# Transposing the centred tokens into PSUM bank 7 and adding them on VectorE, with a reordered set-up and hand-over, in a post-norm attention and local-attention kernel

**Profile.** How to read it: one execution, slowest core, us unless ns; L and a number is a source line. 1 busy time by engine, 2 the same in 40 slices (tenths; PEclk the granted TensorE clock), 3 DMA queues, 4 the chain that set the end, 5 groups by cost and what they waited for, 6 DMA issues and landing times.

```text
span 965.2 us, 21746 instructions
## 1 busy us (share of the span) xinstructions
PE 868.4 (90%) x8575; PEld 702.1 (73%) x8575; DVE 703.1 (73%) x1082; ACT 608.8 (63%) x1341; POOL 554.0 (57%) x304
## 2 busy tenths in 40 slices
PE   4799999996999999999879996999999999789872
PEld 3687778774788888888766765888888888656551
DVE  5356666667799999999724559899999999325775
ACT  1244343443688888888747755888888887656550
POOL 3515343556577677767505568677766776126664
PEclk9699999999899999999989999999999999979996
DMA  7200100001122212211100001211222111100001
GB/s 245 55 1 22 33 23 1 22 1 34 24 46 46 46 35 46 47 39 38 39 1 12 12 1 45 47 41 40 47 45 47 35 35 35 23 1 1 22 22 43
DMA packets 29054, 33.77 MB, mean 35 GB/s; under 512 B 6514, under 2 KB 17692, under 8 KB 28700
## 3 DMA queue, kind: packets, MB, share of 16 engines
q1 hardware_dynamic: 27068, 29.91, 12.9%
q10 hardware_dynamic: 1888, 2.49, 0.8%
HBM read 9.05 MB, written 2.10 MB: 12 GB/s over the span
## 4 chain that ended last, share of the span: by engine, by line
PE 75%; DVE 8%; POOL 6%; issue 4%; ACT 4%; SPq 2%; DMA 0%; POOLq 0%; ACTq 0%; DVEq 0%
PE ps L1347 7%; PE ps L1468 7%; PE ps L1434 6%; PE ps L1414 6%; PE ps L1371 6%; PE ps L1338 5%; PE ps L1339 4%; PE ps L1340 4%; PE ps L1398 3%; PE ps L1694 3%; PE ps L1690 3%; PE ps L1691 2%; PE ps L1365 2%; SPq L303 2%; PE ps L825 2%
## 5 line engine op out<-in xcount | busy, mean ns | idle before, releaser
L1174 POOL TENSOR_TENSOR qkr<-rc,rs 128x1024 f32<-128x1024 f32 x64 | 152.2, 2378 | 119.2 <-DVE qkn L1292 117.5
L1176 POOL TENSOR_TENSOR rn<-ss,mhalf 128x16 f32<-128x16 f32 x64 | 186.3, 2911 | 27.9 <-DVE ss L1314 27.2
L1201 ACT ACTIVATE prb<-ps,nmx 128x128 f32<-128x128 f32 x512 | 138.7, 390 | 1.0 <-DVE nmx L1263 0.9
L1193 ACT ACTIVATE pT<-ps 128x512 f32<-128x512 f32 x128 | 77.9, 608 | 68.4 <-PE ps L1347 68.4
L1278 DVE TENSOR_TENSOR rc<-ps,tcos 128x1024 f32<-128x1024 f32 x64 | 78.3, 1224 | 29.6 <-PE ps L1340 29.4
L1338 PE MATMUL ps<-wqkv_main,hT_rest 128*128 128x512 f32 x192 | 88.5, 461 | 4.1 <-ACT sq L1233 4.1
L1263 DVE TENSOR_REDUCE nmx<-ps 128x4 f32<-128x512 f32 x128 | 82.2, 683 | 11.4 <-PE ps L1371 11.4
L1292 DVE TENSOR_TENSOR qkn<-qkr,rn 128x1024 f32<-128x1024 f32 x64 | 84.6, 1322 | 5.9 <-POOL rn L1176 5.8
L1347 PE MATMUL ps<-ident,prb 128*128 128x128 f32 x512 | 84.2, 288 | 2.4 <-ACT oT L1215 1.4
L1468 PEld LDWEIGHTS ps<-VA,pT 128*64 128x64 f32 x1024 | 65.6, 139 | 23.3 <-issue 22.8
L1284 DVE TENSOR_TENSOR rs<-ps,tsin 128x512 f32<-128x512 f32 x128 | 81.8, 680 | 0.0
(11 more groups left out here) (199 smaller groups left out, 2249.0 us busy)
## 6 DMA issues: line engine op xcount, KB each, us to landing
VA<-VB SPq DMA_DIRECT2D x128, 130.0 KB, 2.3
hT<-XS SPq DMA_DIRECT2D x32, 128.0 KB, 2.3
out<-VB SPq DMA_DIRECT2D x8, 256.0 KB, 2.3
XS<-in_L_ffn_wqkv SPq DMA_DIRECT2D x2, 768.0 KB, 4.3
xin<-in_L_attn_x SPq DMA_DIRECT2D x3, 512.0 KB, 4.0
rel_q<-in_c_rel ACTq DMA_DIRECT2D x1, 1024.0 KB, 7.5
XS<-in_c_rot SPq DMA_DIRECT2D x1, 1024.0 KB
w<-in_L_ffn_w SPq DMA_DIRECT2D x2, 341.0 KB
```

The costliest lines, as they stand in the source:

```text
L1174: nc.gpsimd.tensor_tensor(qkr[:], rc[:], rs[:], ALU.add).then_inc(add_r, 1)
L1176: nc.gpsimd.tensor_tensor(rn16[:, j % 2, :], ss16[:, j % 2, :], mhalf[:], ALU.pow).then_inc(rn_r, 1)
L1201: last = nc.scalar.activation(prb[:, j % 2, k, :], ps[:, BS + f, h * P:(h + 1) * P], ACT.Exp, bias=nmx[:, k:k + 1])
```

**Old kernel.**

- median of 3 runs: 971.96 us (965.32 to 972.93)
- the profiled execution: 967.07 us, of which the profile's span 965.2 us
- busy: TensorE, VectorE, ScalarE, GpSimd: 868.4, 703.1, 608.8, 554.0 us
- mean granted TensorE clock: 0.964

**Task.**

```python
# L0_attn_x: (4, 1024, 128); DEPTH 2, HEADS 8, DIM_HEAD 64, WINDOW 64
x_tilde = x * rsqrt(mean(square(x), -1) + 1e-06) * g_ln
q, k, v = x_tilde @ W_q / tau, x_tilde @ W_k, x_tilde @ W_v
scores = (q + xl_u) @ k.T + rel_shift((q + xl_v) @ (sinusoid_embs(T, D) @ W_r).T)   # causal
wv = softmax(scores) @ v * silu(x_tilde @ W_g)
x = layernorm(x + wv @ W_o)

def layer(x):                                   # twice, over shift_token(x)
    q, k, v = split(shift_token(x) @ wqkv)      # 8 heads
    q, k = rotary_xpos(l2norm(q) * qs, l2norm(k) * ksc)
    x = x + local_attention(q, k, v) @ wo
    h = layernorm(shift_token(x)) * lg + lb
    a, g = split(h @ w1 + b1)
    return x + (a * gelu(g)) @ w2 + b2
x = layernorm(x + layer(layer(x)))
```

**Modification.** All semaphores start from 0 rather than 1, so that no engine raises them first. The loads are regrouped: those that the hidden biases need (feed-forward `w1`, norm vectors, `b1`) come first, on their own semaphore, both layers in one transfer. In the set-up, the rounding of the key table moves from GpSimd to ScalarE, and VectorE folds the maps ahead of the mean square and takes the token means after the heads. GpSimd's weight splits of layer 1 move to earlier batches. The centred tokens are kept whole in f32; TensorE transposes them into bank 7, ScalarE copies them to `xcT`, and VectorE adds them to the output product; ScalarE then only squares. In the last batch, GpSimd's `rstd(1, B - 1)` comes before `fill(-2)`. The core of the diff:

```diff
-FIRST = 1
+FIRST = 0
...
-        xc_main = sb("xc_main", [P, NT, D], F32R, sa)
-        with ExitStack() as whole:
-            xc = sb("xc", [P, NT, D], stack=whole)
-        xc_rest = sb("xc_rest", [P, NT, D], F32R, sa)
+        xcT = sb("xcT", [P, T], stack=sa)
+        xc = sb("xc", [P, NT, D], stack=sa)
...
-        later_loads = [(centre[:], a["c_centre"]), (rot, a["c_rot"]), (wqkv, a["L0_ffn_wqkv"][0])]
+        m3 = HCH[2][1]
+        bias = a["L0_ffn_b1"]
+        hidden_loads = [
+            (w1[:], a["L0_ffn_w1"].rearrange("l d n -> d l n")),
+            (lnv[:, :, 0:1], a["L0_ffn_ln_g"].rearrange("l (p o) -> p l o", o=1)),
+            (lnv[:, :, 1:2], a["L0_ffn_ln_b"].rearrange("l (p o) -> p l o", o=1)),
+        ]
+        for g in range(2):
+            hidden_loads += [
+                *((b1c[:, l, 3 * g:3 * g + 2], bias[l][g * HID:g * HID + 2 * P].rearrange("(c p) -> p c", p=P)) for l in range(L)),
+                (b1c[0:m3, :, 3 * g + 2:3 * g + 3], bias[:, g * HID + 2 * P:(g + 1) * HID].rearrange("l (p o) -> p l o", o=1)),
+            ]
+        later_loads = [
+            (rot, a["c_rot"]), (wqkv, a["L0_ffn_wqkv"][0]),
+            (qks[:, :, 0, :], a["L0_ffn_q_scale"].partition_broadcast(P)),
+            (qks[:, :, 1, :], a["L0_ffn_k_scale"].partition_broadcast(P)),
+            (b2[:].unsqueeze(2), a["L0_ffn_b2"].rearrange("l (p o) -> p l o", o=1)),
+            (centre[:], a["c_centre"]),
+        ]
         for l in range(L):
             later_loads += [
-                (w1[:, l, :], a["L0_ffn_w1"][l]),
-                (lnv[:, l, 0:1], col(a["L0_ffn_ln_g"][l])), (lnv[:, l, 1:2], col(a["L0_ffn_ln_b"][l])),
-                (qks[:, l, 0, :], a["L0_ffn_q_scale"][l].partition_broadcast(P)),
-                (qks[:, l, 1, :], a["L0_ffn_k_scale"][l].partition_broadcast(P)),
+                (w2[:, l, 0:2, :], a["L0_ffn_w2"][l][0:2 * P, :].rearrange("(c p) d -> p c d", p=P)),
+                (w2[0:m3, l, 2, :], a["L0_ffn_w2"][l][2 * P:HID, :]),
                 (wo[:, l], a["L0_ffn_wo"][l].rearrange("(m p) n -> p m n", p=P)),
-                (b2[:, l:l + 1], col(a["L0_ffn_b2"][l])),
             ]
-            for c, (o, m) in enumerate(HCH):
-                later_loads += [
-                    (w2[0:m, l, c, :], a["L0_ffn_w2"][l][o:o + m, :]),
-                    (b1c[0:m, l, c:c + 1], col(a["L0_ffn_b1"][l][o:o + m])),
-                    (b1c[0:m, l, 3 + c:4 + c], col(a["L0_ffn_b1"][l][HID + o:HID + o + m])),
-                ]
-
-        seeded = list(loop_semaphores.values())
-        share = len(seeded) // 3
+
         with nc.Block() as block:
             @block.sync
             def _(sp):
@@ -245,33 +250,21 @@
             def _(act):
                 act.dma_start(xin[:].unsqueeze(1), x_dram[:, 0:1]).then_inc(x_in, 16)
 
-            @block.tensor
-            def _(pe):
-                for s in seeded[0:share]:
-                    pe.sem_inc(s, FIRST)
-
-            @block.vector
-            def _(dve):
-                for s in seeded[share:2 * share]:
-                    dve.sem_inc(s, FIRST)
-
             @block.gpsimd
             def _(pool):
                 nc.gpsimd.memset(XS[:, 0:B, 0:1], 0.0).then_inc(s_init, 1)
                 nc.gpsimd.memset(mhalf[:], -0.5).then_inc(s_init, 1)
                 nc.gpsimd.memset(mean1[:], 1.0 / P).then_inc(s_init, 1)
-                for s in seeded[2 * share:]:
-                    pool.sem_inc(s, FIRST)
...
+                for dst, src in hidden_loads:
+                    sp.dma_start(dst, src, allow_slow_non_contiguous=True).then_inc(s_hidden, 16)
                 for dst, src in later_loads:
-                    sp.dma_start(dst, src).then_inc(s_load2, 16)
+                    sp.dma_start(dst, src, allow_slow_non_contiguous=True).then_inc(s_load2, 16)
...
                 def centred_tokens(b):
                     pool.wait_ge(mean_r, FIRST + 1 + b)
-                    pool.wait_ge(res_mm, FIRST + b * NC)
+                    pool.wait_ge(xc_mm, FIRST + b * NC)
                     nc.gpsimd.tensor_tensor(xc[:], xin[:], xmn[:, 1, :].unsqueeze(2).to_broadcast([P, NT, D]),
                                             ALU.subtract).then_inc(xcf_r, 1)
-                    pool.wait_ge(xcf_r, FIRST + 1 + b)
-                    nc.gpsimd.tensor_copy(xc_main[:], xc[:]).then_inc(xcm_r, 1)
-                    pool.wait_ge(xcm_r, FIRST + 1 + b)
-                    nc.gpsimd.tensor_tensor(xc_rest[:], xc[:], xc_main[:].bitcast(F32),
-                                            ALU.subtract).then_inc(xc_r, 1)
...
                 def first_weights():
-                    pool.wait_ge(s_key, 16)
-                    nc.gpsimd.tensor_copy(KEY_main[:], KEYF[:]).then_inc(s_own, 1)
-                    pool.wait_ge(s_own, 1)
+                    pool.wait_ge(s_ident, 2)
                     nc.gpsimd.tensor_tensor(KEY_rest[:], KEYF[:], KEY_main[:].bitcast(F32), ALU.subtract).then_inc(s_split, 1)
...
+                split_wqkv(0, 1)
                 squares(2)
+                tables(1)
                 token_scale(2)
                 rstd(0, 1)
                 rest_of_positions(0, 2)
@@ -417,8 +406,10 @@
                 rstd(1, 1)
                 rest_of_positions(2, 2)
                 centred_tokens(2)
-                split_hidden(0)
+                pool.wait_ge(s_rest, 16)
+                split_wqkv(1, 2)
                 squares(3)
+                split_hidden(0, 3)
                 token_scale(3)
                 rstd(0, 2)
                 rest_of_positions(0, 3)
@@ -426,10 +417,7 @@
                 rstd(1, 2)
                 rest_of_positions(2, 3)
                 centred_tokens(3)
-                tables(1)
-                pool.wait_ge(s_rest, 16)
-                split_wqkv(1)
-                split_hidden(1)
+                split_hidden(1, 6)
...
+                    rstd(1, B - 1)
                     fill(-2)
-                    rstd(1, B - 1)
...
                     if k == 4:
-                        act.wait_ge(res_mm, FIRST + c + 1 + b * NC)
-                        nc.scalar.activation(ysq, bank, ACT.Square).then_inc(yc_r, 1)
-                        nc.scalar.activation(yc[:], bank, ACT.Copy).then_inc(yc_r, 1)
+                        act.wait_ge(y_r, FIRST + c + 1 + b * NC)
+                        nc.scalar.activation(ysq, yc[:], ACT.Square).then_inc(yc_r, 1)
+
+                def keep_tokens(c, b):
+                    act.wait_ge(xc_mm, FIRST + c + 1 + b * NC)
+                    act.wait_ge(y_r, FIRST + c + (b - 1) * NC if b else FIRST)
+                    nc.scalar.activation(xcT[:, c * CH:(c + 1) * CH], ps[:, 7, :], ACT.Copy).then_inc(xc_r, 1)
...
                         if i == TC:
+                            keep_tokens(0, b)
                             keep_mixed(0, b)
                             if fill:
                                 fill(-5)
@@ -517,6 +510,7 @@
                         tail(1, 0, b)
                         tail(1, 2, b)
                     keep_mixed(1, b)
+                    keep_tokens(1, b)
...
+                act.wait_ge(s_key, 16)
+                nc.scalar.activation(KEY_main[:], KEYF[:], ACT.Copy).then_inc(s_ident, 1)
...
+                    if k == 4:
+                        dve.wait_ge(res_mm, n + 1)
+                        dve.wait_ge(xc_r, n + 1)
+                        nc.vector.tensor_tensor(yc[:], bank, xcT[:, c * CH:(c + 1) * CH], ALU.add).then_inc(y_r, 1)
...
                     rest_of_content(b)
+                    if b:
+                        tail(1, 4, b - 1)
                     position_queries(1, b)
                     rowmax(0, b)
...
-                        dve.wait_ge(yc_r, FIRST + 2 * c + 2 + b * 4)
+                        dve.wait_ge(y_r, n + 1)
...
                         fill(-3, 0)
+                        tail(1, 4, b)
...
                 nc.vector.tensor_tensor(xsq, xin[:], xin[:], ALU.mult).then_inc(xsq_d, 1)
-                mean_square(0)
                 dve.wait_ge(s_maps, 16 * len(map_loads))
                 g = vecs[:, 0:1]
                 nc.vector.tensor_scalar(raw[:, 0, :], raw[:, 0, :], g, 1.0 / TAU, ALU.mult, ALU.mult).then_inc(s_fold, 1)
                 nc.vector.tensor_scalar(raw[:, 1, :], raw[:, 1, :], g, None, ALU.mult).then_inc(s_fold, 1)
+                mean_square(0)
...
-                nc.vector.tensor_copy(masksb[:], masksf).then_inc(s_masks, 1)
-                mean(0)
                 dve.wait_ge(s_rel, 16)
                 heads(0)
+                mean(0)
+                nc.vector.tensor_copy(masksb[:], masksf).then_inc(s_masks, 1)
...
+                        if m == 0 and c == 0:
+                            pe.wait_ge(xc_r, n + 1)
                         if m == 0 and c == 1:
-                            pe.wait_ge(x_r, n)
+                            pe.wait_ge(xc_r, n + 1)
                         pe.wait_ge(u_ev, n + 1)
```

(66 more changed lines are left out.)

**After the run.** The edit saved 0.7% of the run time.

The changed kernel takes 963.79 us (961.55 to 968.97, 12 runs) against 971.27 us before (965.32 to 974.08, 12 runs), a ratio of 0.993 with a 95% interval of 0.9908 to 0.9951. The profiled execution took 962.75 us, with a span of 960.9 us against 965.2. The times of before scatter over 9 us and its profiled execution, 967.07 us, lies in the lower part of them, so the two profiles differ by less (4.3 us) than the medians (7.5 us); what follows compares profiles, stretch by stretch.

A forecast was written before the change was run, and what follows sets the result against it. The prediction took TensorE to set the pace in the first branch. It summed 3 + 11 + 2 + 5 = 21 us off 971.96 us, giving 951, stated as 950 us, range 941 to 959.

The forecast's parts named there:

- 3 us in the set-up: Set-up: VectorE starts earlier, most of TensorE's 1.2 us wait goes, and the mean leaves the way to the heads; 3 us together.
- 11 us at the wait for the bias products: Bias products in the first branch: needed loads first remove the 6.24 us load wait and the half clock; 11 us.
- 2 us from the new token path: Each batch: 8 transposes replace 16 identity products, 1.5 us less, half given back; 2 to 3 us in four batches.
- 5 us at the hand-over: Hand-over: GpSimd's power, put ahead of a window tile's norm, comes at about 236.5 instead of 241.3 us; 5 us.
- removed TensorE products were booked as time: Each batch: sixteen identity products at 1.25 us per eight, 2.5 us, against 1.0 for eight transposes; 1.5 us less.
- this stall: Bank 7, at about 122 us: ScalarE must copy it before the value product and the next batch's transposed tokens.
- half of the 1.5 us saved as given back: Each batch: the bank-7 copy and VectorE's 0.7 us more before the first row maximum return half the saving.
- the relieved GpSimd is not the bound there: Batches of the first branch: GpSimd, with less work, does not limit the gain from the token path; no size given.
- wait and low clock should both go: Bias products: needed loads first end the wait, and 10 us of work since it takes 5 at full clock; 11 us.

**Why the prediction was wrong.**

The prediction summed gains of 3 us in the set-up, 11 us at the wait for the bias products, 2 us from the new token path and 5 us at the hand-over, and forecast 950 us, 941 to 959. The measured time is 963.79 us: a gain of 7.5 us, in the forecast direction, a third of its size.

**The main cause: the new token path, with the collisions it brought, costs about 7 us where the prediction had it save 2.** With the tokens done as before (split by GpSimd, 16 identity products, square and copy on ScalarE) and all else changed, the kernel took 956.71 us, 7.1 us less than the changed one; its span was 951.9 instead of 960.9 us, and 7.4 of these 9.0 us lie in batches 0 to 2, where the clock does not differ between the two. In a further run the changed kernel did GpSimd's old token work as well, into an unused buffer. Batch 2 of that run and batch 2 of the kernel with the tokens as before have the same collisions between GpSimd and VectorE (1.49 and 1.47 us for the scaling of 640 columns) and no low clock, so they differ in the path alone. `UT` is ScalarE's copy of the mixed rows, one in each half of a batch:

| batch 2, us | content queries to first `UT` | to second `UT` | to next content queries |
|---|---|---|---|
| tokens as before | 20.84 | 20.70 | 6.83 |
| new path, GpSimd's work added | 21.57 | 20.82 | 8.08 |
| new path as changed | 22.26 | 20.58 | 8.11 |

That is 0.73 + 0.12 + 1.25 = 2.1 us in this batch. In batch 0, which has no addition of an earlier batch at its head, path and collisions came to 1.8 us. The 2.1 us have three parts.

1. *The step that failed first: removed TensorE products were booked as time.* The prediction took 1.25 us for eight products off the batch, twice, and added 1.0 us for the eight new transposes. From the first output product to the next transposes of probabilities it is 2.61 us with these products and 1.72 without, 0.9 us less, and the distance between the two `UT` copies moved by about 0.1 us. VectorE's addition and its wait for the product stand ahead of its scaling of the last 1,024 probabilities, and TensorE waited for these for 0.80 us at a place where it had not waited before (first the changed kernel, then the tokens as before, batch 1):

```profile
105.60 1.02 PE L766 MATMUL ps<-gsb,woa 128*128 128x512 f32 x2
...
107.32 0.93 PE L828 MATMUL ps<-ident,prob 128*128 128x128 f32 x7
...
111.78 1.09 PE L828 MATMUL ps<-ident,prob 128*128 128x128 f32 x8 [0.80 <-DVE prob L581]
```

```profile
102.25 1.02 PE L759 MATMUL ps<-gsb,woa 128*128 128x512 f32 x2
...
104.86 0.93 PE L815 MATMUL ps<-ident,prob 128*128 128x128 f32 x7
```

The mean share of a busy TensorE hid that at both places the softmax chain through VectorE was next in line.

2. *At the turn of a batch* the four new transposes and the wait for ScalarE's copy out of bank 7 (0.69 us) stand ahead of the value products: 6.8 us became 8.1, in batches 0 to 2. The prediction had named this stall and counted, for it and VectorE's addition together, half of the 1.5 us saved as given back; the turn alone took 1.25 us.

3. *At the head of a batch* the addition comes ahead of VectorE's second half of the position queries. The eight products that stood here are gone too, and (new path with GpSimd's work added, against the tokens as before) the first scores start 0.75 us sooner behind the content-query copy (1.26 instead of 2.01 us), but the first row maximum came 3.67 us behind it instead of 3.31, and by the fifth tile TensorE's transposes of probabilities were 0.25 us later (18.72 instead of 18.47). The new transposes of the first half (0.45 us to the next product) follow there.

**A second cost, inside these 7 us, from "the relieved GpSimd is not the bound there".** GpSimd's engine time was not the matter, but what it meets. In these rows a VectorE instruction that scaled probabilities in SBUF ended only after a GpSimd instruction over 256 or more columns that had begun before it. Without 3.4 us of token work GpSimd's 3.48 us subtraction of the projection weights came earlier and ran from 137.66 to 141.14 us; VectorE's scaling of 512 columns began at 139.37 and ended at 141.42, 2.05 us instead of 0.54, and TensorE stood for 1.40 us. The Trainium skill, SBUF — State Buffer, section Who interferes with whom, says that VectorE in a two-port mode and GpSimd exclude each other for a whole instruction, whoever issues first. It also says that `tensor_scalar` can enter such a mode. These collisions agree, with ends 0.1 to 0.4 us after GpSimd's; one kind of row does not fit "for a whole instruction": beside GpSimd's power over 8 columns, which began at 160.57 us and took 2.14 us, the scaling of 1,024 columns that began at 161.92 took 0.75 us and ended first. Between the kernel with the tokens as before and the changed one, path and collisions are 3.0 and 2.6 us in batches 1 and 2. Against the kernel before, batch 2 grew by 3.4 us: the other 0.8 us came with the split of layer 1's projection weights, which the change moved there from batch 3 (with the tokens as before, batch 2 took 48.4 us against 47.6, and batch 3 43.5 against 44.7). Moving the weight splits freed batch 1 (1.1 us shorter) and brought another GpSimd instruction onto the same scaling in batch 2; the size of this part is therefore only bounded, 0.7 us by the last two rows of the table, 1.1 us by the run with the splits moved.

**Set-up: 3 us forecast, 1.0 measured.** VectorE did start at 5.15 us. TensorE's wait of 1.2 us ahead of the set-up products, most of which the prediction took away, stayed at 1.24 us. And the scaling of the first tokens (two SBUF inputs) met GpSimd's subtraction of the key table, which the change had also brought forward, and took 3.35 us. With that subtraction held back the scaling took 1.23 us and the content queries came another 1.0 us sooner; the transposes had come 1.6 us sooner, but the products behind them started 0.43 us apart until 17.5 us (17.9 in the changed kernel) and 0.23 us apart after that, with a granted clock of 1.00 throughout; why they start so slowly is open. In the time it was not resolved (962.33 against 963.79 us). The Trainium skill, SBUF — State Buffer, section Who interferes with whom, says that a VectorE instruction with two SBUF inputs contends with a GpSimd instruction that reads SBUF; these rows agree (3.35 us beside the subtraction, 1.23 without).

**The wait for the load and the clock: 11 us forecast, about 5.5 measured.** The wait went, as forecast, but the low clock was laid at its door. The rows of before show that the clock fell while the wait was only beginning:

```profile
22.00:23.00 1.00, 0.00 (x0) 0.00 (x0) 0.75 (x2) 1.00 (x2) 0.19 (x1) 1.00 0.86 184
...
25.00:26.00 1.00, 0.69 (x6) 0.48 (x5) 0.96 (x5) 0.50 (x3) 0.00 (x0) 0.82 0.29 49
```

TensorE had been idle ahead of its first scores (22 to 23 us), and the wait began only at 25.7. With the regrouped loads alone, TensorE was fully busy from 25 to 32 us and still at 0.55; the low clock lasted 10.2 instead of 17.1 us, and batch 0 was 5.8 us shorter, 5.4 us in the time. So the wait did not start the low clock; without it the low clock was 6.9 us shorter. The prediction's step "wait and low clock should both go" failed in its second half. What would hold the clock up was not tried.

**The hand-over: 5 us forecast, right in mechanism and size.** With GpSimd's last power put back behind the norm of a window tile, TensorE waited 7.02 us again and the kernel took 969.52 us, 5.7 us more; its stretch from the last `UT` to the sixth square copy of the window tiles went from 38.4 to 43.2 us. Some of it may be the clock: it was low there for 6.8 us instead of 3.4.

The profiles add up: 1.0 + 4.2 - 3.0 - 3.4 + 0.4 + 4.6 + 0.4 = 4.2 us, against 4.3 between the spans. Each of these holds two effects: batch 0, for one, gains 5.8 us by the loads and loses 1.8 us to the token path.

**What to carry to other kernels.**

Before work on the busiest engine is booked as time, ask at the very place which engine is the next in line, and whether the replacement adds to that one: here TensorE had 0.9 us less to do in the middle of a batch and waited 0.8 us for the VectorE that had got 0.7 us more. One more tenant of a PSUM bank cost its fill and the wait for its emptying in series, where the next tenant was due: 1.25 us at each turn. And when an engine that shares something with another is relieved, list what its later long instructions will now run beside.

**What the runs showed of the hardware.**

- A VectorE scaling in SBUF (`tensor_scalar`) that began while a GpSimd instruction over 256 or more columns was running ended 0.1 to 0.4 us after it, and a VectorE product with two SBUF inputs 1.1 us after it: 2.05 us instead of 0.54, and 3.35 instead of 1.23. VectorE instructions that read PSUM were not stretched in these rows (the row maxima, the gate products). Nor was a scaling of 1,024 columns beside GpSimd's power over 8 columns: it took 0.75 us, and the power 2.14 us, against 1.65 in the set-up.
- The clock fell to 0.50 between 23.8 and 25.7 us in all eight kernels, with a wait of 6.2 us just begun in one and TensorE fully busy from 25 to 32 us in another. It stayed low for 17.1 us with that wait, 13.7 with GpSimd's work added and 10.2 in the other six.
- With 109 semaphores no longer raised at the start, the next instructions that issue transfers came at 3.43 instead of 6.56 us. With the loads regrouped and the semaphores raised as before it was 6.57 us.
